# Attention with exact candidates: ScalarE's copies, turns and exponents in another order, the rest of a division inside the rounded steps, gathers that wait for one block at a time

## What was changed

ScalarE's list in a step changes in five places: the turns of half 0 stand between the copies of score blocks 1 and 2, those of half 1 behind block 2; the copy of block 3 stands between the two sines and the cosines; the distance (Abs) stands ahead of the copies of the turned q and k; the key copy for the next head stands between the exponents of half 0 and of half 1. VectorE takes the rest of the division by 3 after 12 of the 15 rounded steps and not behind all of them, forms its query grids ahead of the scales, and finishes head n - 1 behind the filter. GpSimd waits for the rows once per half, and then before each block for the product that frees this block's place.

```diff
--- before.py
+++ after.py
@@ -691,6 +691,7 @@
     HC = TH * CAND
     SMALL_OPS = 10 * (DK // 4 - 1)
     TURN_GROUPS = 2 * TILES
+    REST_AT = 3 * DK // 4
     assert N % 2 == 0 and N >= 6
     with ExitStack() as ctx:
         def sb(name, shape, dt=F32):
@@ -845,14 +846,14 @@
             table = s["kv"].rearrange("b h r d -> (b h r) d")
 
             def gather(n, j, half, used):
-                if used is not None:
-                    wait_alone(gp, pv_ready, used, passed)
                 wait_alone(gp, rows_ready, n * 2 + half + 1, passed)
-                for i in range(HC):
-                    at = half * HC + i
-                    rows = row_of[:, at // CAND, at % CAND:at % CAND + 1]
-                    gp.indirect_dma_start(kv_c[:, j, at, :], None, table,
-                                          bass.IndirectOffsetOnAxis(rows, 0)).then_inc(gathered[half], 16)
+                for t in tiles_of(half):
+                    if used is not None:
+                        wait_alone(gp, pv_ready, used + (t + 1), passed)
+                    for c in range(CAND):
+                        gp.indirect_dma_start(kv_c[:, j, t * CAND + c, :], None, table,
+                                              bass.IndirectOffsetOnAxis(row_of[:, t, c:c + 1], 0)
+                                              ).then_inc(gathered[half], 16)
 
             for n in range(2):
                 for half in range(2):
@@ -860,7 +861,7 @@
             with gp.Fori(0, N // 2 - 1) as two:
                 for j in range(2):
                     for half in range(2):
-                        gather(two * 2 + j + 2, j, half, two * (2 * TILES) + (j * TILES + half * TH + TH))
+                        gather(two * 2 + j + 2, j, half, two * (2 * TILES) + j * TILES)
 
         @block.tensor
         def _(pe):
@@ -1001,23 +1002,25 @@
                         last = act.activation(diag[:, part, i, :], ident[:, :], ACT.Copy, scale=w2[:, t, c:c + 1])
                     last.then_inc(diag_ready, 1)
 
-            def exponents(m):
-
-                for half in range(2):
-                    act.wait_ge(max_ready, m * 2 + half + 1)
-                    for t in tiles_of(half):
-                        last = act.activation(w2[:, t, :], w2[:, t, :], ACT.Exp, bias=stats[:, 1, t:t + 1],
-                                              accum_out=stats[:, 2, t:t + 1])
-                    last.then_inc(exp_ready, 1)
-
-            def waves(m):
+            def exponents(m, half):
+
+                act.wait_ge(max_ready, m * 2 + half + 1)
+                for t in tiles_of(half):
+                    last = act.activation(w2[:, t, :], w2[:, t, :], ACT.Exp, bias=stats[:, 1, t:t + 1],
+                                          accum_out=stats[:, 2, t:t + 1])
+                last.then_inc(exp_ready, 1)
+
+            def turns(m, half):
+
+                act.wait_ge(inv_ready, m * 2 + half + 1)
+                for t in tiles_of(half):
+                    last = act.activation(wi[:, t, :], w2[:, t, :], ACT.Copy, scale=stats[:, 4, t:t + 1])
+                last.then_inc(turn_ready, 1)
+
+            def waves(m, j, ahead):
 
                 for half in range(2):
                     at = span(half)
-                    act.wait_ge(inv_ready, m * 2 + half + 1)
-                    for t in tiles_of(half):
-                        last = act.activation(wi[:, t, :], w2[:, t, :], ACT.Copy, scale=stats[:, 4, t:t + 1])
-                    last.then_inc(turn_ready, 1)
                     for t in tiles_of(half):
                         act.activation(w1[:, t, :], w2[:, t, :], ACT.Square, scale=stats[:, 3, t:t + 1])
                     act.drain()
@@ -1027,6 +1030,8 @@
                     act.wait_ge(frac_ready, m * 2 + half + 1)
                     act.activation(wi[:, at, :].bitcast(F32), wi[:, at, :], ACT.Sin, scale=TURN_STEP,
                                    bias=biases[:, 3:4]).then_inc(sin_ready, 1)
+                if ahead >= 1:
+                    scores(m + 2, 1 - j, range(TH, TH + 1))
                 for half in range(2):
                     act.wait_ge(sin_used, m * 2 + half + 1)
                     for t in tiles_of(half):
@@ -1037,16 +1042,21 @@
             def step(n, j, before, ahead):
 
                 if ahead >= 1:
-                    scores(n + 1, 1 - j, range(0, TH + 1))
+                    scores(n + 1, 1 - j, range(0, 2))
                 if before:
-                    waves(n - 1)
+                    turns(n - 1, 0)
+                if ahead >= 1:
+                    scores(n + 1, 1 - j, range(2, TH))
+                if before:
+                    turns(n - 1, 1)
+                    waves(n - 1, j, ahead)
                 if ahead < 0:
                     turned_weights(n - 1, 0)
                     turned_weights(n - 1, 1)
                     return
                 key_grid(n, j, 1)
                 if ahead >= 1:
-                    scores(n + 1, 1 - j, range(TH + 1, TILES))
+                    scores(n + 1, 1 - j, range(TH + 1 if before else TH, TILES))
                 if before:
                     turned_weights(n - 1, 0)
                 act.wait_ge(masked, n + 1)
@@ -1058,13 +1068,14 @@
                                bias=biases[:, 0:1]).then_inc(trunc_ready, 1)
                 if before:
                     turned_weights(n - 1, 1)
+                act.wait_ge(rest_ready, n + 1)
+                act.activation(w1[:, :, 0:S], w1[:, :, 0:S], ACT.Abs, bias=biases[:, 2:3]).then_inc(dist_ready, 1)
                 if ahead >= 2:
                     turned_qk(n + 2)
-                act.wait_ge(rest_ready, n + 1)
-                act.activation(w1[:, :, 0:S], w1[:, :, 0:S], ACT.Abs, bias=biases[:, 2:3]).then_inc(dist_ready, 1)
+                exponents(n, 0)
                 if ahead >= 1:
                     key_grid(n + 1, 1 - j, 0)
-                exponents(n)
+                exponents(n, 1)
 
             act.wait_ge(ident_ready, 2)
             turned_qk(0)
@@ -1132,6 +1143,12 @@
                 dve.drain()
                 dve.tensor_tensor(low, cross[:, :, :], low, ALU.subtract).then_inc(products_ready, 1)
                 dve.drain()
+
+            def rests(n):
+
+                dve.wait_ge(trunc_ready, n + 1)
+                dve.scalar_tensor_tensor(w1[:, :, 0:S], wi[:, :, 0:S], -3.0, w1[:, :, 0:S], ALU.mult,
+                                         ALU.add).then_inc(rest_ready, 1)
 
             acc, grid, low, high = (lanes[:, i, :, :] for i in range(4))
 
@@ -1168,6 +1185,8 @@
                         c = cands(half)
                         before_last(at + 8 + half)
                         dve.tensor_tensor(acc[:, c], high[:, c], low[:, c], ALU.add).then_inc(small_ops, 1)
+                    if i == REST_AT:
+                        rests(n)
                 dve.drain()
 
             def candidate_filter(j):
@@ -1243,13 +1262,15 @@
                 dve.tensor_tensor(out[:, :, :], ps[:, 7, 0:TILES * DK].rearrange("p (t d) -> p t d", d=DK),
                                   stats[:, 3, :].unsqueeze(2).broadcast_to([P, TILES, DK]),
                                   ALU.mult).then_inc(out_ready, 1)
+                dve.drain()
 
             def step(n, j, before, ahead):
 
+                if ahead >= 0:
+                    queries(j)
                 if before:
                     scales(n - 1, 0)
                 if ahead >= 0:
-                    queries(j)
                     grid_products(n, j, 0)
                 if before:
                     scales(n - 1, 1)
@@ -1271,13 +1292,10 @@
                     largest(n + 1, 1 - j, 1)
                     next_base()
                 rounded_steps(n, j)
-                dve.wait_ge(trunc_ready, n + 1)
-                dve.scalar_tensor_tensor(w1[:, :, 0:S], wi[:, :, 0:S], -3.0, w1[:, :, 0:S], ALU.mult,
-                                         ALU.add).then_inc(rest_ready, 1)
                 candidate_filter(j)
+                filtered(n, j)
                 if before:
                     finish(n - 1)
-                filtered(n, j)
 
             dve.wait_ge(ident_ready, 2)
             largest(0, 0, 0)
```

## The computation

```python
scores = jnp.einsum('bhqd,bhkd->bhqk', q, k) / jnp.float32(math.sqrt(D_K))
int_scores = (jnp.abs(scores) * PHI_INT).astype(jnp.int32)     # PHI_INT = 1618
mod9 = int_scores % 9
chaos = (mod9 == 0) | (mod9 == 3) | (mod9 == 6)
scores = scores * jnp.where(chaos, jnp.float32(PHI_INV), jnp.float32(1.0))
attn = jax.nn.softmax(scores, axis=-1)
attn = attn * (jnp.sin(C1 * attn) * jnp.exp(-(attn * attn) / PHI) + jnp.cos(C2 * attn))
ctx = jnp.einsum('bhqk,bhkd->bhqd', attn, v)
```

## Where the time went without the edit

| what | value |
|---|---|
| time, median of 3 runs | 12757.14 us (12755.49 to 12761.2) |
| the profiled execution: its own time, its span | 12759.28 us, 12757.6 us |
| busy share of the span: PE, DVE, ACT, POOL | 72%, 83%, 67%, 30% |
| attention's part of the span | about 5,000 to 12,000 us |
| VectorE busy in 8000:10215 | 1956.52 us of 2215 |
| ScalarE busy in 8000:10215 | 1519.16 us of 2215 |
| one head: from VectorE's first scale (L1215) at 7999.90 us to that at 8107.15 us | 107.25 us |
| TensorE: the same product (L913) of one block and of the next, 8040.28 and 8047.32 us | 7.04 us |
| granted clock of TensorE in 8000:10215 | 0.51 |

### Profiler output for the unedited kernel

The page is one execution under the profiler, slowest core; times in us unless marked ns, Lnnn a source line. Parts: engine busy times, 40 slices in busy tenths (PEclk is TensorE's granted clock), DMA queues, the critical chain, the costliest instruction groups (busy, mean ns, idle before and its releaser), DMA issues. The chain is left out here.

```text
span 12757.6 us, 137206 instructions
## 1 busy us (share of the span) xinstructions
PE 9197.1 (72%) x37498; PEld 7484.1 (59%) x37498; DVE 10528.1 (83%) x20352; ACT 8486.6 (67%) x11259; POOL 3888.0 (30%) x3197
## 2 busy tenths in 40 slices
PE   3799999999999999455555555555555555555588
PEld 2578877888778887344444444444444444444455
DVE  5688888888888888888888888888888888888532
ACT  0577777877777776566666666666666666666511
POOL 0000000000000000655555555555555555555310
PEclk7899999999999999555555555555555555555555
DMA  2100000000000000111111111111111111111100
GB/s 71 24 11 11 11 11 9 6 11 11 11 11 11 11 11 12 39 37 37 37 37 38 37 37 37 37 37 37 37 37 37 37 37 38 37 37 37 32 25 8
DMA packets 530647, 347.44 MB, mean 27 GB/s; under 512 B 471796, under 2 KB 472308, under 8 KB 529847
## 3 DMA queue, kind: packets, MB, share of 16 engines
q0 software_dynamic: 104576, 218.88, 6.5%
q1 hardware_dynamic: 425270, 120.39, 4.4%
HBM read 278.64 MB, written 60.31 MB: 27 GB/s over the span
## 5 line engine op out<-in xcount | busy, mean ns | idle before, releaser
L854 POOL DMA_INDIRECT b_kv_c<-kv,b_row_of x3072 | 3809.4, 1240 | 3023.2 <-PE b_ps L913 2065.5
L627 DVE SCALAR_TENSOR_TENSOR p_part<-p_grid,p_ps 128x1024 fp32r<-128x1024 f32 x3276 | 3996.3, 1221 | 603.9 <-ACT p_grid L642 602.7
L642 ACT ACTIVATE p_grid<-p_ps,p_m_col 120x1024 f32<-120x1024 f32 x3276 | 3650.5, 1116 | 1067.8 <-PE p_ps L663 1066.7
L657 PE MATMUL p_ps<-p_table,p_z_high 72*128 72x512 f32 x6656 | 2090.1, 395 | 84.7 <-DMA p_z_low<-z_cut 74.3
L663 PE MATMUL p_ps<-p_part,p_z_low 128*120 128x512 f32 x6552 | 2064.3, 396 | 0.0
L654 PE MATMUL p_ps<-p_part,p_unit 128*128 128x512 f32 x6552 | 2046.7, 393 | 0.0
L886 PE MATMUL b_ps<-b_k_t,b_q_t 64*128 64x374 f32 x1536 | 916.3, 777 | 1287.0 <-ACT b_sc L971 1245.3
L898 PE MATMUL b_ps<-b_ident,b_w 128*124 128x128 f32 (+1 forms) x2304 | 628.0, 423 | 1588.9 <-DVE b_w L1237 1588.9
L657 PEld LDWEIGHTS p_ps<-p_table,p_z_high 72*128 72x128 f32 x6656 | 1258.3, 189 | 378.3 <-issue 90.8
L913 PE MATMUL b_ps<-b_kv_c,b_diag 128*128 128x64 f32 x6144 | 1470.7, 421 | 0.0
L898 PEld LDWEIGHTS b_ps<-b_ident,b_w 128*124 128x124 f32 (+1 forms) x2304 | 491.7, 253 | 1658.3 <-DVE b_w L1237 1658.3
(11 more groups left out here) (248 smaller groups left out, 12263.5 us busy)
## 6 DMA issues: line engine op xcount, KB each, us to landing
b_kv_c<-kv,b_row_of POOLq DMA_INDIRECT x3072, 2.5
p_z_high<-z_cut SPq DMA_DIRECT2D x832, 3.8 KB
p_z_high<-z_cut SPq DMA_DIRECT2D x832, 1.9 KB
p_z_low<-z_cut SPq DMA_DIRECT2D x832, 15.0 KB
b_k<-kv SPq DMA_DIRECT2D x384, 32.0 KB, 1.7
b_q<-q SPq DMA_DIRECT2D x384, 32.0 KB, 1.7
b_v<-kv SPq DMA_DIRECT2D x384, 32.0 KB
c_heads<-ctx POOLq DMA_DIRECT2D x48, 256.0 KB, 3.5
```

The costliest lines, as they stand in the source:

```text
L627: dve.scalar_tensor_tensor(banked(part[:, x, :]), banked(grid[:, x, :]), M_PROJ, total(x), ALU.subtract, ALU.subtract).then_inc(part_ready ...
L642: act.activation(banked(grid[0:ROWS, x, :]), total(x)[0:ROWS, :, :], ACT.Identity, bias=m_col[0:ROWS, :]).then_inc(grid_ready[x], 1)
L657: pe.matmul(total(x)[:, half, :], z_high[0:TABLE_ROWS, x, slot, :], table[:, k // CHUNK, 512 * half:512 * half + 512], start=(k == 0), sto ...
L854: gp.indirect_dma_start(kv_c[:, j, at, :], None, table, bass.IndirectOffsetOnAxis(rows, 0)).then_inc(gathered[half], 16)
```

## Timing with the edit

Faster: a run takes 3.4% less time than it did.

| kernel | median | runs | against the kernel before on the same chip |
|---|---|---|---|
| before | 12759.17 us | 12755.49 to 12765.58 | |
| changed | 12329.7 us | 12323.66 to 12333.09 | 0.9662, 95% interval 0.9646 to 0.9679 |

The change makes the kernel 429 us faster. In the traces, over some 22 heads from 7900 us on, a head took 107.1 us on average and now takes 100.45, in turn some 102.2 and 98.6. The first part of the page of the changed kernel shows busy time, share of the span and instructions.

A forecast was written before the change was run, and what follows sets the result against it. VectorE was taken to set attention's period, idling 10 us per head and 3.3 after the change; 6.7 us times 62 steady heads is 415, and 12757 - 415 gives 12342, rounded to 12345 us, range 12260 to 12500.

The forecast's parts named there:

- VectorE is the limit and its four waits are the room: Attention: VectorE sets a head's period; its four waits are 9.0 us per head, 10 with small ones; 6.7 should go.
- The gather starts some 14 us sooner: GpSimd, waiting block by block instead of for three used blocks, starts each half some 14 us sooner, at 7 us per block.
- The gather wait goes and with it VectorE's wait for the exponents: ScalarE's 6.1 us per head for the gather goes; exponents no longer stand behind the key copy, so VectorE's 3.4 us goes.
- A turn fills the pause for the score block, the wait for the turns goes, and the sine's wait shrinks to 1.4: ScalarE: a 2.54 us turn fills the third score block's pause; VectorE's 0.9 us turns wait goes, sine wait 3.9 becomes 1.4.
- The early rest takes away the 0.8 us at the filter: VectorE takes the division's rest earlier, so the distance is ready before the filter and its 0.8 us wait goes.
- 0.8 us of wait for the first key copy comes back: The first key copy, now behind the exponents, should cost 0.8 us of returning wait.
- The terms of what stays idle: Per head in attention: 1.4 us at the sines, 0.3 added to the cosine wait of 0.5, 0.8 key copy; 3.3 with small gaps.
- The feared way to slower: ScalarE held for the rest, then late with q and k turns and second exponents: 1 us more per head, about 12820 us.

## Review

### Why the prediction was right in its time, and which of its steps were off

The time was forecast at 12345 us and measured at 12329.7. The main cause of the 429 us is that VectorE, which sets the period of a head in attention, waits 3.6 us per head where it waited 10. Its waits in a stretch of 2215 us were 69.6 us for the exponents, 80.4 for the sine, 19.6 for the turns and 16.9 for the distance. After the change the first, third and fourth are gone and the second is 17.1. Two parts of the change do this together, and neither does all of it alone: with only the gathers waiting block by block the kernel took 12530.5 us (221 us gained), with only the new order and the gathers waiting per half 12785.5 us (34 us lost, where before took 12751.9). On top of the gathers' wait, the turns and the copy of score block 3 in their new places give 184 us; all the rest of the new order together gives some 17, which is not clear of the noise.

- VectorE is the limit and its four waits are the room: held. The forecast was 6.7 us per head, and in the traces a head went from 107.1 to 100.45 us, which is 6.7. Times the 62 heads of the forecast that is 415 us; the other 14 of the 429 us are not traced.
- The gather starts some 14 us sooner: held. From TensorE's first turned weight to the first gather it was 22.8 us (8037.47 to 8060.27) and is 9.1 (8058.75 to 8067.82), 13.7 less.
- The gather wait goes and with it VectorE's wait for the exponents: the size was right. Only, in every second head 3.1 to 3.6 us of idle time stand in its place, as told below. And the role of the gathers was taken too small, as a late arrival at one key copy. They close a loop: a head's gathers need the products of an earlier head, these need ScalarE's copies of the weights, and these stand behind ScalarE's copy of the keys of half 1 (the second key copy), which needs the gathers. With the wait per half and the new order it is 82.4 us from a head's first gather to its second key copy and 24.7 us from there to the next head's first gather, 107.1 us in all (108.3 in every second head). That is longer than VectorE's 100, and it sets the time: both key copies of every head wait for their gather. Leaving out a quarter of the gathers in that kernel brought it from 12785.5 to 12319.8 us, with no other operation removed. So the wait per block is what lets the new order pay, by shortening the second part from 24.7 us to 11.6.
- This loop was not the limit before. There the last gather was over at 8026.9 and its key copy began at 8034.89, 8 us later and with no wait. Without that slack the loop would come to some 101 us (an estimate: 73.9 of gathers, 1.7 from the last of them to the copy, 25.4), under the 107 of that time but not under the 100 that the new order aims at. And its 48 gathers took longer in the kernel with the new order and the wait per half, 80.7 us: the last five run beside VectorE's products of the weights and take 2.1 to 2.7 us each, where 0.94 is usual, which makes 7 us.
- A turn fills the pause for the score block, the wait for the turns goes, and the sine's wait shrinks to 1.4: held, at 0.8. With the turns and the copy of score block 3 put back, and nothing else, the kernel took 12513.9 us, 184 us more, and the sine's wait was 67.5 us again.
- The early rest takes away the 0.8 us at the filter: seen in the trace alone; the wait line is gone. The rest and the distance were not put back by themselves, nor was VectorE's own new order (query grids first, the finish behind the filter), so what each is worth is open.
- 0.8 us of wait for the first key copy comes back: it didn't. The key copy ended ahead of VectorE's need of it in both kinds of heads.
- What the sum had not in it: 3.1 to 3.6 us in every second head at the head of VectorE's loop, 1.6 us per head. With four heads in a round of this loop instead of two there were 5 such waits in the stretch instead of 11, and the kernel took 12261.5 us, 68 less. Before the change they lay inside the 3.5 us wait for the exponents. The terms of what stays idle were 1.4 for the sine, 0.8 for the cosine, 0.8 for the key copy and 0.3 of small gaps, 3.3 in all; measured were 0.8, 0.5, 0 and some 0.7, and 1.6 for the loop, 3.6 in all. The sum came out well partly by luck: three terms were too large, the small gaps were too small, and one term was left out.

The feared way to slower, ScalarE late behind the rest of the division, did not show: ScalarE waits 6 us per head for the rest, and again 6 us for the maxima behind it, so nothing of it reaches VectorE.

### What to carry to other kernels

Removing waits of the limiting engine by a new order pays only until the next closed loop through the other engines is as long; add up such a loop (here gathers, key copy, products, gathers) from the rows before counting on the sum of waits. When a buffer is freed piece by piece, let the refill wait piece by piece, above all where the refill is a long serial list. When a wait of some 3 us ends, look for what it covered: here the way back of the loop, of which four heads per round instead of two took half away (the kernel became 68 us faster).

### What the runs showed of the hardware

- VectorE's way back to the head of its loop (two heads, some 490 timed instructions) costs 3.1 to 3.6 us if no wait covers it; with four heads in a round its number fell from 11 to 5 in the same stretch and its length stayed. The Trainium skill, "Runtime: NRT & Kernel Launch", section "Instruction fetch mechanics", states that a taken branch to a target outside of the two pages held forces a fetch before execution goes on. The idle time agrees with it; no run here shows the fetch itself.
- ScalarE's table load can run ahead of a wait: in the changed kernel it ran at 8010.44 and the exponents began at 8017.93, so its 1.28 us left the path, on which it had stood before behind the key copy (8102.73, the exponents at 8104.03).
- Most of the gather's instructions on GpSimd take 0.94 us in these traces. The one beside the rest of the division on VectorE (4.82 us, int32 and f32 inputs of 128x4488) takes 4.6 to 6.2 us, and those beside VectorE's products of the weights (f32 inputs of 128x2268, 2.5 us each) take 2.1 to 2.7 us. The Trainium skill, "SBUF — State Buffer", section "SBUF: two separate sides", names an exclusive lock on a port pair that VectorE and GpSimd share; a VectorE operation with two SBUF inputs takes it only against a GpSimd operation that reads SBUF. The longer gathers agree with this if the gather's instruction reads its row numbers from SBUF itself. No run here shows that, nor took VectorE's instruction away.
